# A graph-network and mixing block on one core: where two additions and one square stand in a window that four engines share

## The chip, the cores and the metric

One core of a Trainium2 chip runs the whole block; no other core takes part. The metric is the device time of one execution in microseconds. The kernel before ran three times: 2704.69 us in the median, 2702.26 to 2709.54. Names of engines: PE is TensorE (PEld its weight loads), DVE is VectorE, ACT is ScalarE, POOL is GpSimd, SP is SyncE; a "q" behind a name is that engine's sequencer.

## The reference

The input is x, 6250 nodes of 256 features, and 100,000 edges (src, dst), sorted by dst. Cut to what matters here:

```python
xn = layernorm(x)
# two graph layers: gather the rows of the edges' ends, sum them per node
def gnn_layer(x, row, col, W, b, g, beta):
    agg = segment_sum(x[col], row)                 # 100,000 gathered rows, 6250 sums
    h = (x + agg / max(deg, 1)) @ W.T + b
    return silu(layernorm(h) * g + beta)
# the mix branch on the same xn, node by node (a sequence of length 1 each)
t  = relu(batchnorm(conv(logmap0(proj(xn)), w_qkv)))
s  = conv(conv(t, w_dw), w_pw)                     # grouped: six 128 x 128 blocks
t2 = scale_by_norm(concat(t, s))
q, k, v = relu(t2.q), relu(t2.k), t2.v             # 16 groups of 32
out = (v * sum(k)) * q / (v + 1e-15)               # per group
fx = scale_by_norm(w_res @ scale_by_norm(out) + b_res)
x = x + gnn(gnn(xn)) + fx
x = x + slice_attention(layernorm(x))              # 8 heads, 64 slices
```

## The kernel before, in words

The nodes lie as 125 partitions by 50 tiles of 256 features. The program has these stages in order of time: the edges are sorted by the tile of the node that sums them (DVE, to about 340 us); **the window of layer 0**, in which the edge sums of the first graph layer and the whole mix branch run together; the rest of layer 0 (linear, layer norm, SiLU); layer 1 with the attention's first half, by a plan of ticks; and a tail. The change touches the window of layer 0 alone.

**The sums.** POOL gathers 128 rows of the table with each indirect DMA (L674): 784 chunks in 98 groups of 8, into a ring of 4 groups. Before a group goes into a slot of the ring that was used before, POOL waits for `slots_free`, which SP raises (L587) when PE has multiplied the last quad that reads the old group; SP also tells PE what has landed (`landed`, wait at L572). PE multiplies a "quad" of four chunk slots with their one-hot matrices (L1234, 8 matmul instructions a quad) into one of four banks of the accumulator memory, in turn; DVE adds the bank to the tile's sums (L1900) and frees the bank with `agg_added`. ACT makes the one-hots of 8 slots with L789 and L791, two halves ahead. There are 248 quads, two in each of 124 "halves". PE loads the slot numbers of sixteen slots ahead of every second half.

**The mix branch.** Tile t goes through "slots" that are numbered like the halves: slot i holds step k of tile t where i = 2t + k, so that each half works on several tiles at once, each in another step, and 50 tiles take 111 slots. Every engine runs its own list of steps in slot i; semaphores alone tie them. What matters of it:

- even slots, PE: step 2, the qkv matmuls of tile t (L1251, L1253), which wait among others for `rT_ready` of tile t-1 and `s_kept` of tile t-2; step 8, the transposes of o (L1262); step 10, the output matmuls (L1270).
- odd slots, PE: step 1, transposes of the input (L1281); steps 3 and 5, transposes of r and the matmuls to s (L1291, L1297, L1303).
- even slots, ACT: step 2, the copy of hT (L810); step 4, the copies of rT (L818, L819) that raise `rT_ready`; step 6, the copy of s out of the banks (L823, raises `s_kept`) and the squares of s (L825, raise `norms2_ready`); step 8, the squares of o (L830, raise `on2_ready`), which wait for `o_ready`; step 12 (L835).
- odd slots, ACT: roots of norms (L841, L845, raise `norms_ready`, `on_ready`), relu (L851), copies of oT and ft (L858, L864), squares of t (L867).
- even slots, DVE: steps 6 and 8, norms (L1910 to L1915), the next input's scale (L1919), and the products of q, k and v (L1921 to L1925).
- odd slots, DVE: steps 7, 9 and 11: factors, the division (L1930 to L1954) and o itself (L1958, raises `o_ready`), then ft (L1963).

**The order on each engine.** PE runs the half's two quads and then its slot (`window(products, mix_slot)`). ACT runs its slot and then the one-hots of two halves ahead. DVE runs the half's two additions and then its slot where the half is even, and its slot and then the two additions where it is odd (`sums_and_slot`). All three go through their lists strictly in order, so an instruction that waits holds up what stands behind it.

Of the kernel before, what the change touches and what calls it, by code (L numbers as in the profile page):

```python
# [17 lines left out]
ACT = mybir.ActivationFunctionType  # L18
AX = mybir.AxisListType

N, D = 6250, 256
# [24 lines left out]
HALVES = 2 * NSL // ROUND  # L46
# [3 lines left out]
SLOTS = 2 * (NM - 1) + 13  # L50
# [151 lines left out]
def at_slot(i, k):  # L202


    t, odd = divmod(i - k, 2)
    return t if not odd and 0 <= t < NM else None


def parity_count(t):

    return t // 2 + 1


def window(step, slot):


    for half in range(max(HALVES, SLOTS)):
        if half < HALVES:
            step(half)
        if half < SLOTS:  # L220
            slot(half)
# [8 lines left out]
def slots_of():  # L230

    return NT + LN_Z + 1
# [26 lines left out]
def gps_kernel(nc, a, out):  # L259

    ctx = ExitStack()
    with ctx:
# [3 lines left out]
        def sem(name):  # L266
            return ctx.enter_context(nc.semaphore(name))
# [24 lines left out]
        def carve(arena, at, shape, dt=F32, parts=P):  # L292

            n = 1
            for s in shape:
                n *= s
            words = n if dt in (F32, I32) else (n + 1) // 2
            v = arena[0:parts, at:at + words]
            if dt != F32:
                v = v.bitcast(dt)  # L300
            if len(shape) == 2:
                v = v.rearrange("p (a b) -> p a b", b=shape[1])
            elif len(shape) == 3:
                v = v.rearrange("p (a b c) -> p a b c", b=shape[1], c=shape[2])
            return v, at + words
# [107 lines left out]
        o_ring, o = carve(nodes_all, o, [2, 2 * D], F32, PT)  # L413
# [4 lines left out]
        junk, o = carve(nodes_all, o, [2 * CH3], F32, PT)  # L418
# [77 lines left out]
        def s(name):  # L496

            if name not in sems:
                sems[name] = sem(name)
            return sems[name]  # L500
# [199 lines left out]
        def _(act):  # L700
            ao = Order(act, s("act_order"))
# [75 lines left out]
            for l in range(2):  # L777
# [20 lines left out]
                def load_rows(t, l=l):  # L798

                    act.dma_start(hin_w[:, t % 2, :], table_d[0][:, t, :]).then_inc(s(f"hin_loaded{t % 2}"), 16)  # L800

                def mix_slot(i, l=l):
                    g = lambda t: t
                    c = lambda t, k, n=1: sm[:, t % 6, k:k + n]
                    t = at_slot(i, 2)
                    if t is not None:
                        act.wait_ge(s("hin_turned"), g(t) + 1)
                        if g(t) >= 2:
                            act.wait_ge(s("qkv_made"), g(t) - 1)
                        act.activation(hT_ring[:, 2 * (t % 2):2 * (t % 2) + 2, :], ps[:, 6, 0:2 * PT].rearrange("p (k c) -> p k c", k=2), ACT.Copy).then_inc(s("hT_ready"), 1)  # L810
                        if t + 2 < NM:
                            load_rows(t + 2)
                    t = at_slot(i, 4)
                    if t is not None:
                        act.wait_ge(s("r_turned"), g(t) + 1)
                        if g(t) >= 1:
                            act.wait_ge(s("s_made"), g(t))
                        act.activation(rT[:, 0:4, :], ps[:, 2, 0:4 * PT].rearrange("p (k c) -> p k c", k=4), ACT.Copy).then_inc(s("rT_ready"), 1)  # L818
                        act.activation(rT[:, 4:6, :], ps[:, 0:2, CH3 // 2:CH3 // 2 + PT], ACT.Copy).then_inc(s("rT_ready"), 1)  # L819
                    t = at_slot(i, 6)  # L820
                    if t is not None:
                        act.wait_ge(s("s_made"), g(t) + 1)
                        ao.link(act.activation(cat[:, t % 3, CH3:].rearrange("p (a b) -> p a b", a=2), ps[0:PT, 0:2, 0:CH3 // 2], ACT.Copy))  # L823
                        act.sem_inc(s("s_kept"), 1)
                        ao.link(act.activation(junk[:, CH3:], cat[:, t % 3, CH3:], ACT.Square, accum_out=c(t, 1)))  # L825
                        act.sem_inc(s("norms2_ready"), 1)
                    t = at_slot(i, 8)
                    if t is not None:
                        act.wait_ge(s("o_ready"), g(t) + 1)
                        ao.link(act.activation(junk[:, 0:2 * D], o_ring[:, t % 2, :], ACT.Square, accum_out=c(t, 3)))  # L830
                        act.sem_inc(s("on2_ready"), 1)
                    t = at_slot(i, 12)
                    if t is not None:
                        act.wait_ge(s("ft_kept"), g(t) + 1)
                        ao.link(act.activation(junk[:, 0:D], ft[:, t % 2, :], ACT.Square, accum_out=nf2[:, g(t):g(t) + 1]))  # L835
                        act.dma_start(mix_d[:, g(t), :], ft[:, t % 2, :]).then_inc(s(f"mix_stored{t % 2}"), 16)

                    t = at_slot(i, 7)
                    if t is not None:
                        act.wait_ge(s("norms2_clipped"), g(t) + 1)  # L840
                        act.activation(c(t, 5, 2), c(t, 5, 2), ACT.Sqrt).then_inc(s("norms_ready"), 1)  # L841
                    t = at_slot(i, 9)
                    if t is not None:
                        act.wait_ge(s("on2_clipped"), g(t) + 1)
                        act.activation(c(t, 15), c(t, 15), ACT.Sqrt).then_inc(s("on_ready"), 1)  # L845
                    t = at_slot(i, 3)
                    if t is not None:
                        act.wait_ge(s("qkv_made"), g(t) + 1)
                        if g(t) >= 3:
                            act.wait_ge(s("o_ready"), g(t) - 2)  # L850
                        ao.link(act.activation(cat[:, t % 3, 0:CH3].rearrange("p (a b) -> p a b", a=2), ps[0:PT, 0:2, 0:CH3 // 2], ACT.Relu))  # L851
                        act.sem_inc(s("relu_done"), 1)
                    t = at_slot(i, 9)
                    if t is not None:
                        act.wait_ge(s("o_turned"), g(t) + 1)
                        if g(t) >= 2:
                            act.wait_ge(s("ft_made"), g(t) - 1)
                        act.activation(oT_ring[:, 4 * (t % 2):4 * (t % 2) + 4, :], ps[:, 2, 0:4 * PT].rearrange("p (k c) -> p k c", k=4), ACT.Copy).then_inc(s("oT_ready"), 1)  # L858
                    t = at_slot(i, 11)
                    if t is not None:  # L860
                        act.wait_ge(s("ft_made"), g(t) + 1)
                        if t >= 2:
                            act.wait_ge(s(f"mix_stored{t % 2}"), 16 * parity_count(t - 2))
                        act.activation(ft[:, t % 2, :], ps[0:PT, 6, D:2 * D], ACT.Copy).then_inc(s("ft_out"), 1)  # L864
                    t = at_slot(i, 3)
                    if t is not None:
                        ao.link(act.activation(junk[:, 0:CH3], cat[:, t % 3, 0:CH3], ACT.Square, accum_out=c(t, 0)))  # L867
# [620 lines left out]
        def _(dve):  # L1488
# [381 lines left out]
            for l in range(2):  # L1870
# [12 lines left out]
                def additions(half):  # L1883
                    for q in (2 * half, 2 * half + 1):
                        addition(q)
# [199 lines left out]
                        link(dve.reciprocal(head8[:, k % 2, 2, :], head8[:, k % 2, 1, :]))  # L2085
                        dve.tensor_tensor(each, each, per_head(2).unsqueeze(3).to_broadcast([PT, 2, H // 2, G]), ALU.mult).then_inc(s("w_ready"), 1)  # L2086

                def sums_and_slot(half):

                    if half % 2 == 1 and half < SLOTS:  # L2090
                        mix_slot(half)
                    if half < HALVES:
                        additions(half)
                    if half % 2 == 0 and half < SLOTS:
                        mix_slot(half)

                if l == 0:
                    for half in range(max(HALVES, SLOTS)):
                        sums_and_slot(half)
                    dve.wait_ge(s("agg_added"), NQ)  # L2100
                    link(dve.tensor_scalar(cols[:, 3, :], acc[:, :, D], 1.0, None, ALU.max))
                    link(dve.reciprocal(rdeg[:, :], cols[:, 3, :]))
                    for i in range(slots_of()):
                        post_slot(i)
                    dve.wait_ge(s("silu_done"), NT)
                else:
                    factor_rows()
                    for tick, items in enumerate(PLAN):
                        if tick < NQ:
                            addition(tick)  # L2110
                        set_up(tick)
                        for st, k in items:
                            second_step(st, k, tick)
# [43 lines left out]
```

## Time and profile before

| | |
|---|---|
| median of 3 runs | 2704.69 us |
| the profiled execution: its own time | 2704.69 us |
| the profiled execution: span from the first to the last instruction | 2702.9 us |
| mean granted clock of PE, as a share of the full one | 0.902 |
| busy: PE / DVE / ACT / POOL | 2140.8 / 1512.6 / 1596.0 / 1533.4 us |
| gathers (L674), both layers | 1568, of 972 ns in the mean |

A busy time is the sum of an engine's instructions; it doesn't say whether anyone waited for them. The rows further down do: a bracket at the end of a row is the idle time of that engine ahead of it, and what ended it. The granted clock is 1.00 where PE runs at 2.4 GHz and 0.50 where it runs at 1.2 GHz. Window times count from the first instruction.

### The profile page before, as it was taken

The numbers are of one execution on the slowest core, as the hardware profiler recorded it, in microseconds if no ns is written. First come the engines' busy times: TensorE is split into PE (matmuls) and PEld (weight loads), VectorE is DVE, ScalarE is ACT, GpSimd is POOL, SyncE is SP. The second block draws the span as 40 slices with busy tenths as digits, with TensorE's granted clock in tenths as the row PEclk, the third lists the DMA queues.
The fourth block names the chain that finished last, engine by engine and source line by source line (L and its number), as shares of the span: only waits on it lengthen the run. The fifth ranks groups of instructions, "written<-read, shape, count | busy, mean of one in ns | idle before, by whom it ended". The sixth has DMA issues, their size and how long they took to land.

```text
span 2702.9 us, 35302 instructions
## 1 busy us (share of the span) xinstructions
PE 2140.8 (79%) x9037; PEld 1566.7 (58%) x9037; DVE 1512.6 (56%) x3581; ACT 1596.0 (59%) x3867; POOL 1533.4 (57%) x1591
## 2 busy tenths in 40 slices
PE   1377679999999999986586667787888877897799
PEld 1254257777677767765453545555556655565478
DVE  8899956677667667661158323444444444446511
ACT  5131049898889888875345556565566656565322
POOL 0000077777777777777700777777777777774000
PEclk9688769999999999998887788899899989898799
DMA  7020033444344434333352434444444444443312
GB/s 197 19 71 6 0 97 114 120 120 118 117 119 120 118 117 118 116 112 110 105 123 91 126 118 133 128 135 128 124 131 128 135 132 128 127 129 113 93 50 61
DMA packets 132041, 293.68 MB, mean 109 GB/s; under 512 B 31098, under 2 KB 76506, under 8 KB 128975
## 3 DMA queue, kind: packets, MB, share of 16 engines
q0 software_dynamic: 75584, 208.18, 26.6%
q1 hardware_dynamic: 17266, 44.84, 6.1%
q10 hardware_dynamic: 39000, 38.41, 4.7%
q8 instruction: 83, 1.36, 0.2%
q14 instruction: 108, 0.88, 0.1%
HBM read 259.31 MB, written 32.00 MB: 108 GB/s over the span
## 4 chain that ended last, share of the span: by engine, by line
POOL 52%; issue 18%; DVE 14%; PE 13%; ACT 1%; DMA 1%; DVEq 0%; ACTq 0%; SPq 0%; POOLq 0%
POOL whole L674 52%; DVE arena_a L1565 3%; PE ps L1483 3%; DVE arena_a L1566 3%; PE ps L1234 2%; PE ps L1322 1%; PE ps L1475 1%; PE ps L1056 1%; PE ps L1388 1%; DVE lnst L1594 1%; DVE arena_a L1515 1%; DVE whole L1985 1%; DMA whole<-table,arena_a 1%; DVE whole L1672 1%; DMA arena_a<-in_dst_dram 0%
## 5 line engine op out<-in xcount | busy, mean ns | idle before, releaser
L674 POOL DMA_INDIRECT whole<-table,arena_a x1568 | 1524.3, 972 | 701.4 <-issue 476.2
L1234 PE MATMUL ps<-whole 128*125 x3968 | 1016.1, 408 | 295.5 <-issue 115.3
L1234 PEld LDWEIGHTS ps<-whole 128*125 128x125 f32 x3968 | 781.9, 202 | 489.9 <-issue 363.8
L1900 DVE TENSOR_TENSOR whole<-ps,whole 125x257 f32 (+1 forms) x496 | 210.2, 424 | 915.6 <-PE ps L1234 896.4
L789 ACT ACTIVATE arena_b<-iota_row,arena_a 128x125 f32<-128x125 f32 (+1 forms) x1496 | 459.0, 387 | 84.8 <-PE ps L1234 42.4
L791 ACT ACTIVATE whole<-arena_b,ones 128x1000 f32<-128x1000 f32 (+1 forms) x248 | 279.9, 1129 | 8.1
L780 ACT ACTIVATE arena_b<-iota_row,arena_a 128x125 bf16<-128x125 f32 x488 | 153.5, 387 | 33.8 <-issue 21.8
L1954 DVE RECIPROCAL whole<-whole 125x512 f32<-125x512 f32 x50 | 167.7, 3353 | 1.7
L1253 PE MATMUL ps<-arena_b,whole 128*125 128x384 f32 x400 | 156.6, 514 | 0.0
L663 POOL IOTA whole<- 1x992 f32 x1 | 0.9, 948 | 239.3 <-DVEq L1689 239.3
L976 ACT ACTIVATE whole<-whole 125x512 f32<-125x512 f32 x50 | 31.6, 631 | 164.4 <-DVE whole L2081 164.2
L1393 PE MATMUL ps<-arena_b,whole 125*128 125x257 f32 x400 | 102.1, 400 | 12.2 <-DVE whole L2086 12.2
L1388 PE MATMUL ps<-arena_b 128*125 128x512 f32 x200 | 109.2, 672 | 0.0
L1393 PEld LDWEIGHTS ps<-arena_b,whole 125*128 125x128 f32 x400 | 79.9, 203 | 33.4 <-DVE whole L2086 18.0
L1483 PE MATMUL ps<-arena_b 128*125 128x256 f32 x400 | 94.6, 379 | 0.2 <-ACT arena_b L1033 0.2
L1270 PE MATMUL ps<-arena_b,whole 128*125 128x256 f32 x400 | 94.6, 379 | 0.0
L1253 PEld LDWEIGHTS ps<-arena_b,whole 128*125 128x125 f32 x400 | 67.5, 188 | 45.2 <-issue 18.7
L1565 DVE TENSOR_TENSOR arena_a<-arena_a 128x448 f32<-128x448 f32 (+1 forms) x127 | 81.8, 644 | 4.4
L1566 DVE TENSOR_TENSOR arena_a<-arena_a 128x448 f32<-128x448 f32 (+1 forms) x127 | 80.9, 637 | 0.0
L1483 PEld LDWEIGHTS ps<-arena_b 128*125 128x125 f32 x400 | 71.1, 188 | 9.1 <-ACT arena_b L1033 0.5
L1270 PEld LDWEIGHTS ps<-arena_b,whole 128*125 128x125 f32 x400 | 71.1, 188 | 8.6
L2138 DVE TENSOR_TENSOR whole<-ps,whole 125x256 f32<-125x256 f32 x50 | 21.2, 424 | 96.9 <-PE ps L1483 96.9
(438 smaller groups left out, 3063.8 us busy)
## 6 DMA issues: line engine op xcount, KB each, us to landing
whole<-table,arena_a POOLq DMA_INDIRECT x1568
table<-whole SPq DMA_DIRECT2D x9, 1120.0 KB
whole<-table ACTq DMA_DIRECT2D x50, 125.0 KB
mix_rows<-whole ACTq DMA_DIRECT2D x50, 125.0 KB
arena_a<-table ACTq DMA_DIRECT2D x50, 125.0 KB
arena_b<-in_x_dram ACTq DMA_DIRECT2D x50, 125.0 KB
arena_b<-mix_rows ACTq DMA_DIRECT2D x50, 125.0 KB
x_rows<-whole ACTq DMA_DIRECT2D x50, 125.0 KB
```

The lines of the kernel that those rows point to most:

```text
L674: pool.indirect_dma_start(gat[:, GRP * slot + k, 0:D], None, table[l], bass.IndirectOffsetOnAxis(ap=s_dst[:, n:n + 1], axis=0)).then_inc(s ...
L789: ins = act.activation(far[:, k, :], iota_row[:, :], ACT.Abs, bias=s_row[:, grp * GRP + k:grp * GRP + k + 1])
L791: ao.link(act.activation(onehot[:, GRP * (grp % RG):GRP * (grp % RG + 1), :], far, ACT.Relu, scale=-1.0, bias=ones[:, 0:1]))
L1234: mm = pe.matmul(ps[0:PT, banks[at % len(banks)], 0:width], onehot[:, ROUND * (r % 2) + QS * k + n, :], gat[:, bass.ds(slots[QS * k + n], ...
L1253: mm = pe.matmul(ps[0:PT, n, 0:CH3 // 2], hT_ring[:, 2 * (t % 2) + k, :], wqkv_w[:, k, cs], start=False, stop=(k == 1))
L1270: mm = pe.matmul(ps[0:PT, 6, D:2 * D], oT_ring[:, 4 * (t % 2) + j, :], wres_w[:, j, :], start=(j == 0), stop=(j == 3))
L1393: mm = pe.matmul(ps[:, j, 0:257], ffw[:, k, j // 2, j % 2 * P:(j % 2 + 1) * P], xl_ring[:, k % XL_RING, :], start=(k == 0), stop=(k == NT ...
L1483: mm = pe.matmul(ps[0:PT, 4 + t % 2, 0:D], wT_ring[:, 4 * (t % 2) + j, :], m_out[:, j, :], start=(j == 0), stop=(j == 3))
L1565: do.mark(dve.tensor_tensor(out_lo, lo, up, ALU.min))
L1566: do.mark(dve.tensor_tensor(out_up, lo, up, ALU.max))
L1900: dve.tensor_tensor(to, ps[0:PT, banks[at % len(banks)], 0:width].unsqueeze(1), to, ALU.add).then_inc(s("agg_added"), 1)
L1954: link(dve.reciprocal(ev[:, 1, :], ev[:, 0, :]))
```

## The change

Two code blocks change places. On ACT, step 8 of an even slot (the squares of o) moves from behind steps 4 and 6 to the front of them, behind step 2. On DVE, the additions of an odd half now stand ahead of its slot, as they do in an even half. Layer 1, which has its own plan, is not touched, and no instruction is added or taken away.

```diff
--- before.py
+++ after.py
@@ ACT, mix_slot @@
                         if t + 2 < NM:
                             load_rows(t + 2)
+                    t = at_slot(i, 8)
+                    if t is not None:
+                        act.wait_ge(s("o_ready"), g(t) + 1)
+                        ao.link(act.activation(junk[:, 0:2 * D], o_ring[:, t % 2, :], ACT.Square, accum_out=c(t, 3)))
+                        act.sem_inc(s("on2_ready"), 1)
                     t = at_slot(i, 4)
                     if t is not None:
                         act.wait_ge(s("r_turned"), g(t) + 1)
...
                         ao.link(act.activation(junk[:, CH3:], cat[:, t % 3, CH3:], ACT.Square, accum_out=c(t, 1)))
                         act.sem_inc(s("norms2_ready"), 1)
-                    t = at_slot(i, 8)
-                    if t is not None:
-                        act.wait_ge(s("o_ready"), g(t) + 1)
-                        ao.link(act.activation(junk[:, 0:2 * D], o_ring[:, t % 2, :], ACT.Square, accum_out=c(t, 3)))
-                        act.sem_inc(s("on2_ready"), 1)
@@ DVE @@
-                def sums_and_slot(half):
-
-                    if half % 2 == 1 and half < SLOTS:
-                        mix_slot(half)
-                    if half < HALVES:
-                        additions(half)
-                    if half % 2 == 0 and half < SLOTS:
-                        mix_slot(half)
-
                 if l == 0:
-                    for half in range(max(HALVES, SLOTS)):
-                        sums_and_slot(half)
+                    window(additions, mix_slot)
```

On DVE, at the border between an even slot and the odd half behind it, the first place where o is made: the addition is L1900, the even slot ends with L1925, the odd slot begins with L1930.

```order
 L1925 TENSOR_TENSOR whole<-whole 125x512 [waits dve_order]
-L1930 RECIPROCAL sm<-sm 125x1 [waits dve_order,norms_ready]
+L1900 REGISTER_ALU [waits dve_order,agg_added,agg_made]
+L1900 REGISTER_ALU
+L1900 ISA
+L1900 TENSOR_TENSOR whole<-ps,whole 125x257
+L1900 REGISTER_ALU [waits agg_made,agg_added]
+L1900 REGISTER_ALU
+L1900 ISA
+L1900 TENSOR_TENSOR whole<-ps,whole 125x257
+L1930 RECIPROCAL sm<-sm 125x1 [waits norms_ready]
```

The two additions, with their waits for PE's products (`agg_made`), now stand ahead of the whole odd slot; its last instruction but one is L1958, which raises `o_ready`.

On ACT, one even slot of the window before (L810 is step 2, L818 and L819 step 4, L823 and L825 step 6, L830 step 8):

```order
326 L810 ACTIVATE whole<-ps 128x250 [waits act_order,qkv_made,hin_turned]
327 L800 DMA whole<-table 125x256
328 L818 ACTIVATE whole<-ps 128x500 [waits s_made,r_turned]
329 L819 ACTIVATE whole<-ps 128x250
330 L823 ACTIVATE whole<-ps 125x768 [waits s_made]
331 L825 ACTIVATE whole,sm<-whole 125x768 [waits act_order]
332 L830 ACTIVATE whole,sm<-whole 125x512 [waits act_order,o_ready]
```

The same slot of the changed kernel, where the lines have moved by five or six (L816 is the square of o, L823 and L824 copy rT, L828 and L830 are the copy and the squares of s):

```order
326 L810 ACTIVATE whole<-ps 128x250 [waits act_order,qkv_made,hin_turned]
327 L800 DMA whole<-table 125x256
328 L816 ACTIVATE whole,sm<-whole 125x512 [waits o_ready]
329 L823 ACTIVATE whole<-ps 128x500 [waits act_order,s_made,r_turned]
330 L824 ACTIVATE whole<-ps 128x250
331 L828 ACTIVATE whole<-ps 125x768 [waits s_made]
332 L830 ACTIVATE whole,sm<-whole 125x768 [waits act_order]
```

The square, and its wait for `o_ready`, moved from the end of the slot to a place ahead of both copies out of the banks. Line numbers in the rest of the text are those of the kernel before.

## Rows read from the trace of the kernel before

**Rows 1.** The page: the chain of work that ended last, shares by engine.

```profile
POOL 52%; issue 18%; DVE 14%; PE 13%; ACT 1%; DMA 1%; DVEq 0%; ACTq 0%; SPq 0%; POOLq 0%
```

**Rows 2.** Waits of POOL, 340 to 1420 us: waiter, releaser, us in total, times, longest.

```profile
POOL whole L674 <- SPq L587: 2.8, 2, 2.5
```

**Rows 3.** Timeline of POOL, first and last gather of layer 0: start us, us, instruction.

```profile
341.60 1.11 POOL L674 DMA_INDIRECT whole<-table,arena_a  x1 [93.81 <-DVEq L1829]
...
1351.89 0.95 POOL L674 DMA_INDIRECT whole<-table,arena_a  x1 [0.30 <-issue]
```

**Rows 4.** Timeline of PE: starts of slots 6 and 100.

```profile
418.24 0.37 PE L1251 MATMUL ps<-arena_b,ones 3*125 3x384 bf16 x1
...
1173.08 2.00 PE L1234 MATMUL ps<-whole 128*125 x8 [1.41 <-SPq L572]
1175.01 0.37 PE L1251 MATMUL ps<-arena_b,ones 3*125 3x384 bf16 x1
```

**Rows 5.** Busy us (instructions) of PE, PEld, DVE, ACT, POOL; PE's clock, DMA share, GB/s.

```profile
400.00:1180.00 780.00, 740.46 (x3568) 563.78 (x3567) 535.85 (x1283) 674.13 (x1687) 596.02 (x605) 0.99 0.40 118
```

**Rows 6.** Waits of PE, 400 to 1180 us.

```profile
PE ps L1234 <- DVE whole L1900: 11.8, 34, 0.4
```

**Rows 7.** Timeline of PE, DVE and ACT, one turn from 605 to 623 us.

```profile
606.75 3.64 PE L1234 MATMUL ps<-whole 128*125 x16
612.91 3.73 PE L1234 MATMUL ps<-whole 128*125 x16 [0.35 <-DVE whole L1900]
616.58 0.37 PE L1251 MATMUL ps<-arena_b,ones 3*125 3x384 bf16 x1
622.21 4.02 PE L1234 MATMUL ps<-whole 128*125 x16
...
605.64 0.16 DVE L1930 RECIPROCAL sm<-sm 125x1 f32<-125x1 f32 x1 [0.36 <-ACT sm L841]
611.25 0.75 DVE L1958 SCALAR_TENSOR_TENSOR whole<-whole,sm 125x512 f32<-125x512 f32 x1
617.37 0.14 DVE L1910 TENSOR_SCALAR sm<-sm 125x1 f32<-125x1 f32 x1
621.12 0.17 DVE L1930 RECIPROCAL sm<-sm 125x1 f32<-125x1 f32 x1 [0.30 <-ACT sm L841]
...
612.60 0.59 ACT L818 ACTIVATE whole<-ps 128x500 f32<-128x500 f32 x1 [0.26 <-PE ps L1303]
613.34 0.82 ACT L823 ACTIVATE whole<-ps 125x768 f32<-125x768 f32 x1
615.33 0.63 ACT L830 ACTIVATE whole<-whole 125x512 f32<-125x512 f32 x1
616.18 0.42 ACT L835 ACTIVATE whole<-whole 125x256 f32<-125x256 f32 x1
620.76 0.20 ACT L841 ACTIVATE sm<-sm 125x2 f32<-125x2 f32 x1
```

**Rows 8.** Timeline of PE: products behind two longer gaps.

```profile
728.26 3.79 PE L1234 MATMUL ps<-whole 128*125 x8 [3.64 <-SPq L572]
...
1152.55 5.41 PE L1234 MATMUL ps<-whole 128*125 x16 [4.54 <-SPq L572]
```

**Rows 9.** As rows 5, in stretches of 2 us behind the first gap.

```profile
728.00:730.00 2.00, 1.74 (x4) 1.46 (x5) 0.00 (x0) 1.97 (x6) 1.70 (x2) 0.50 0.52 159
730.00:732.00 2.00, 2.00 (x6) 1.06 (x5) 0.00 (x0) 0.35 (x1) 1.39 (x3) 0.50 0.32 90
732.00:734.00 2.00, 2.00 (x5) 1.12 (x5) 1.51 (x7) 0.30 (x2) 1.48 (x2) 0.63 0.43 127
734.00:736.00 2.00, 2.00 (x7) 0.94 (x6) 1.90 (x4) 0.00 (x0) 1.61 (x2) 1.00 0.34 90
```

**Rows 10.** Timeline of PE and DVE: the window's last two quads, the last addition.

```profile
1358.04 5.44 PE L1234 MATMUL ps<-whole 128*125 x16 [7.95 <-issue]
...
1363.86 0.42 DVE L1900 TENSOR_TENSOR whole<-ps,whole 125x257 f32 x1 [1.31 <-PE ps L1234]
```

## Prediction, as written before the result was known

> **What bounds the kernel now.** I read the chain of work that ended last first: 52% of it is one line of POOL, L674, the gathers, and PE has 13% [rows 1]. Then the waits of POOL in layer 0: once started it waits for the ring of gathered rows (SPq L587) only 2.8 us in all [rows 2]. Its first gather starts at 341.60, its last ends at 1351.89 + 0.95 = 1352.84 [rows 3]: 1011.2 us for 784 gathers, 1.290 us each. The sums take 124 halves, so two halves (one even, one odd, from here on "a turn", one node tile of the mix branch) use 784 / 62 = 12.65 gathers, or 16.3 us. The start of the even slots' first matmul (L1251) confirms that pace: slot 6 at 418.24, slot 100 at 1175.01, 47 turns, 16.10 us each [rows 4]. So a turn is paced by the gathers, but barely: over 400 to 1180 us PE is busy 740 of 780 us at a clock of 0.99 and ACT 674 [rows 5]. A loop of dependences that takes longer than 16.3 us a turn will show in full; one that stays below costs nothing.
>
> **The change, part by part.** No instruction is added or removed; DVE's and ACT's instructions change places, PE's, POOL's and SP's do not.
>
> DVE, gain. In an odd half the mix slot stood ahead of the two additions, and now stands behind them. The profile puts 34 short waits of PE ahead of the even halves' products down to such an addition, 11.8 us [rows 6, 7]. But a quad waits only for the addition four quads back, which in an even half is one of the even half before; the gap falls where PE loads the next sixteen slot numbers, in every second half. So the gain is nothing to 11.8 us, and I take nothing; the gathers would swallow it anyway.
>
> DVE, cost. The odd slot makes o (L1930 to L1958, ending in the increment of o_ready). Before, it started at 605.64, 1.1 us ahead of the odd half's products (606.75), since it waited only for norms [rows 7]. Now it waits until both odd quads are multiplied and added. What that takes is read from an even half, where the additions already stand ahead: products start at 612.91, DVE begins its slot at 617.37, so 4.46 us [rows 7]. The chain itself takes 611.25 + 0.75 - 605.64 = 6.36 us [rows 7]. o_ready now comes 10.8 us after the odd products start, where it came 5.25 us after.
>
> ACT. The square of o (slot 8) waited for o_ready behind rT (L818, L819) and the copy of s (L823); now it stands ahead of them. Queued behind the waiting square are exactly those two, and the even slot's first matmul on PE, L1251, waits for both: rT of tile t-1 and s of tile t-2 are made by ACT in the same slot in which PE starts tile t. Before, rT began at 612.60 and s was out at 613.34 + 0.82 = 614.16, 2.4 us ahead of 616.58, when PE came to L1251: hidden. Now the path from o_ready is the square, 615.33 to 616.06, with the next instruction at 616.18 (0.85 us), rT to the start of the s copy (613.34 - 612.60 = 0.74), the s copy (0.82): 2.41 us [rows 7]. Two handovers between engines lie in it (DVE to ACT, ACT to PE); from L841's end at 620.96 to the L1930 that it releases at 621.12 it is 0.16, so 0.32 for both.
>
> PE closes the loop: from L1251 to the next odd products, 616.58 to 622.21, 5.63 us [rows 7]. In it stand the transposes of o and the output matmuls, and the odd products come behind them.
>
> The new loop: 4.46 + 6.36 + 2.41 + 0.32 + 5.63 = 19.2 us a turn against 16.10. PE gets from the odd products to L1251 in 616.58 - 606.75 = 9.8 us, and the loop's other parts take 13.55, so PE stands still 3.7 us in each turn, always at the same place. The other input of DVE's odd slot has room: from ACT's s copy to the end of L841 it took 620.96 - 613.34 = 7.6 us, and after the change the s copy stands 4.46 + 6.36 + 0.16 + 0.85 + 0.74 = 12.6 us into the turn, so L841 is done at 20.2, while DVE has added the next odd quads at 19.2 + 4.46 = 23.7. The extra turn length makes the ring fill, and POOL will wait for it.
>
> **What the idle time does to PE's clock.** Nothing in the trace of before shows such a gap in every turn, but it shows single ones. After the wait of 3.64 us the granted clock reads 0.50, 0.50 and 0.63 in three stretches of 2 us and then 1.00: 1.2 GHz to about 733.5 us, and 2.4 GHz again [rows 9]. The first quad took 3.79 us where one behind a short wait takes 2.00 [rows 4, 8], and the work from 728.26 to 733.5 took twice as long as it would have, so 2.6 us are lost. After the wait of 4.54 us two quads took 5.41 us instead of 3.73, 1.7 lost [rows 7, 8]. The slowed work would be L1251 to L1270, all of it on the loop. From below the price is 0 a turn (no fall), from these rows 1.7 to 2.6; I take 2.0, nearer to the second, whose gap is the longer one. A turn is then 21.2 us, and PE then works without a break for some 15 us, in the course of which the full clock came back behind the gap of rows 9.
>
> The Trainium skill ("TensorE: Matmul & The Clock Gate", HAM oscillation) describes a loop whose wait recurs in every pass and restarts each pass at the low clock. The trace agrees for single gaps; no row of before has them in a series in this stretch. By the page every turn pays, which is the sum below; if its rule did not hold here, it would be the second case.
>
> **The sum.** The coupling starts with slot 8 and PE's first matmul of slot 100 is the last of its kind: 47 turns x (21.2 - 16.10) = 239.7 us. Behind slot 100 comes a stretch that the gathers pace, 1175.01 to 1363.86 (the last addition) before [rows 4, 10]. There something is given back: before, PE was waiting for landed rows, so POOL was 5.2 us past what PE needed (1352.84 to 1358.04) [rows 3, 10]; after, the ring of four groups of eight gathers (10.3 us a group) stands between half full and full. That is 10 to 26 us of gathers already issued; I take 17. Everything behind the window (the rest of layer 0, layer 1, the tail) moves as a block. Own time 2702.9 of span and 1.8 around it is 2704.7, which is also the median of the three runs: 2704.7 + 239.7 - 17 = 2927.4 us.
>
> **Rivals.**
> (1) The loop closes, but the clock holds. For it: PE had 95% busy time here, and a wait of 1.41 us left the first quad behind it at 2.00 us [rows 4]. Against it: both longer gaps, of 3.64 and 4.54 us, about as long as this one. Then 47 x (19.2 - 16.1) - 17 = +129: 2833 us.
> (2) Not slower. The square's wait ends before PE needs rT, because additions and slot fit side by side and the gathers still pace the turn. Decided at a turn of 16.3 us: the loop above would have to be 2.9 us shorter than its rows. What speaks for it: the upper bound of DVE's gain above, and POOL is 76% busy and waits for nothing now. Price: 0, at best -11.8 us: 2693 to 2705 us. The Trainium skill ("Perfetto Trace Analysis", Identifying the Most-Contended Engine) would look at the engine with the highest occupancy, PE here, and take its gaps away, which is what the DVE edit does; by that the time is the lower end, 2693. The trace already speaks against the page's use here, since POOL and not PE is what the chain runs through.
> (3) The low clock lasts. If each gap keeps PE at 1.2 GHz through the even slot and the odd products (5.63 + 3.64 us double) a turn is 28.5 us: 47 x 12.4 - 17 = +566, 3270 us. For it: no row shows the clock under a gap that recurs in every turn, and the mean over the whole span is only 0.902. Against it: behind the gap of rows 9 the clock returned within 6 us of work.
> That the change does nothing isn't a case of its own; it is in (2).
>
> **How the numbers follow.** Forecast 70%, (1) 19%, (2) 7%, (3) 4%. The forecast's own bounds: the clock's 1.7 to 2.6 gives turns of 20.9 to 21.8 us, and with the give-back of 10 to 26 that is +200 to +258: 2905 to 2963 us, its own range. I stop at 2960, and the range goes down to take in (1): 2815 to 2960. Under 0.3% (8 us) a measurement cannot tell this kernel from itself. (2) splits into 3% faster by more than that and 4% within it; slower 93%.
>
> **What would show it.** In the profile after: POOL waiting for the ring (SPq L587) in layer 0 for over 150 us in place of 2.8; its last gather at about 1565; PE idle nearly 4 us ahead of each L1251 and the start of L1251 every 21 us; ACT waiting for DVE's L1958 ahead of the square of o; no PE waits for L1900; mean clock about 0.85 between 450 and 1400 us; the layers behind unchanged in length. Wrong if L1251 still starts every 16 us (case 2), if the gap is there at a clock near 1.0 (case 1), or if the gap is not ahead of L1251 but elsewhere.

## The result and the profile after

The changed kernel takes 2907.01 us in the median of 4 runs (2904.99 to 2909.01), the kernel before 2707.11 in the same comparison: a ratio of 1.074, 95% interval 1.0722 to 1.076. It is 200 us slower. The forecast was 2927 us, with a range of 2815 to 2960.

The page's chain, for [rows 1]. POOL has lost half of its share, and the lines of the predicted loop have come in: DVE's division and o (L1954, L1958), ACT's square of o (L816 in the changed kernel), rT (L823) and the copy of s (L828).

```profile
PE 32%; POOL 26%; DVE 23%; issue 11%; ACT 5%; DMA 1%; DVEq 0%; ACTq 0%; SPq 0%; POOLq 0%
POOL whole L674 26%; PE ps L1234 9%; PE ps L1253 8%; DVE whole L1954 5%; DVE arena_a L1565 3%; PE ps L1483 3%; PE ps L1270 3%; DVE arena_a L1566 3%; PE ps L1322 2%; PE ps L1251 1%; DVE whole L1958 1%; ACT whole L816 1%; ACT whole L828 1%; ACT whole L823 1%; PE ps L1388 1%
```

The waits of the changed kernel: the first two rows from 340 to 1600 us, the other two from 450 to 1380. The columns are those of [rows 2].

```profile
POOL whole L674 <- SPq L587: 222.5, 47, 10.5
PE ps L1251 <- ACTq L829: 164.9, 47, 3.9
...
ACT whole L816 <- DVE whole L1958: 231.8, 45, 5.5
PE ps L1234 <- issue: 15.0, 44, 0.4
```

POOL waited 2.8 us for the ring [rows 2] and now waits 222.5. PE stands ahead of L1251 in 47 turns, 164.9 us in all, for L829, which is the increment of `s_kept` behind the copy of s. ACT stands ahead of the square of o. The last row answers to [rows 6]: the short waits of 0.34 us ahead of the even halves are still there, 44 of them in 45 turns, only no longer put down to DVE's additions.

One turn in the timeline, for [rows 7] and [rows 4] (PE, then DVE, then ACT; start us, us, instruction, idle time ahead of it):

```profile
418.66 0.37 PE L1251 MATMUL ps<-arena_b,ones 3*125 3x384 bf16 x1
...
807.28 0.34 PE L1251 MATMUL ps<-arena_b,ones 3*125 3x384 bf16 x1 [3.50 <-ACTq L829]
807.56 1.95 PE L1253 MATMUL ps<-arena_b,whole 128*125 128x384 f32 x4
809.94 2.56 PE L1253 MATMUL ps<-arena_b,whole 128*125 128x384 f32 x4
814.49 3.64 PE L1234 MATMUL ps<-whole 128*125 x16
820.65 3.74 PE L1234 MATMUL ps<-whole 128*125 x16 [0.34 <-issue]
827.88 0.34 PE L1251 MATMUL ps<-arena_b,ones 3*125 3x384 bf16 x1 [3.50 <-ACTq L829]
...
1387.30 0.34 PE L1251 MATMUL ps<-arena_b,ones 3*125 3x384 bf16 x1 [3.51 <-ACTq L829]
...
803.86 0.75 DVE L1958 SCALAR_TENSOR_TENSOR whole<-whole,sm 125x512 f32<-125x512 f32 x1
818.86 0.15 DVE L1930 RECIPROCAL sm<-sm 125x1 f32<-125x1 f32 x1
824.46 0.75 DVE L1958 SCALAR_TENSOR_TENSOR whole<-whole,sm 125x512 f32<-125x512 f32 x1
...
804.64 0.63 ACT L816 ACTIVATE whole<-whole 125x512 f32<-125x512 f32 x1 [5.17 <-DVE whole L1958]
805.53 0.59 ACT L823 ACTIVATE whole<-ps 128x500 f32<-128x500 f32 x1 [0.17 <-ACT whole L816]
806.28 0.82 ACT L828 ACTIVATE whole<-ps 125x768 f32<-125x768 f32 x1
```

The loop can be read off: odd products at 814.49, DVE's odd slot at 818.86 (4.37 us), o at 825.21 (6.35), and from o at 804.61 over the square, rT and the copy of s to L1251 at 807.28 (2.67), then 7.21 us to the next odd products. That is 20.60 us, and L1251 starts every 20.60 us. The two groups of multiplications L1253 take 1.95 and 2.56 us where they took 1.55 each, as in this row of the kernel before:

```profile
616.88 1.55 PE L1253 MATMUL ps<-arena_b,whole 128*125 128x384 f32 x4
```

The clock behind the gap, for [rows 9], in stretches of 2 us:

```profile
806.00:808.00 2.00, 0.72 (x3) 0.44 (x4) 0.07 (x1) 1.88 (x5) 1.57 (x2) 1.00 0.31 94
808.00:810.00 2.00, 2.00 (x6) 0.60 (x4) 1.67 (x7) 1.53 (x7) 1.39 (x3) 0.65 0.37 114
810.00:812.00 2.00, 2.00 (x4) 1.09 (x4) 1.54 (x3) 1.97 (x7) 1.70 (x2) 0.50 0.59 161
812.00:814.00 2.00, 2.00 (x12) 1.66 (x11) 0.00 (x0) 1.71 (x4) 1.39 (x3) 1.00 0.31 96
```

The clock reads 1.00 up to 808, falls some 1.3 us after PE has begun to work again (807.28), and is back at 812. Over the whole stretch (for [rows 5]) the mean is 0.91, and the window ends with the last addition at 1565.42 (for [rows 10]):

```profile
450.00:1380.00 930.00, 756.41 (x3317) 547.80 (x3315) 502.96 (x1214) 629.60 (x1573) 554.84 (x568) 0.91 0.32 93
...
1553.21 0.95 POOL L674 DMA_INDIRECT whole<-table,arena_a  x1 [0.30 <-issue]
...
1565.42 0.43 DVE L1900 TENSOR_TENSOR whole<-ps,whole 125x257 f32 x1 [1.31 <-PE ps L1234]
```

So the window is 1565.42 - 1363.86 = 201.6 us longer. Of that, 47 turns from slot 6 (418.66) to slot 100 (1387.30) have 20.61 us each instead of 16.10, which is 212 us; the stretch behind slot 100 has shrunk from 188.9 to 178.1 us, 10.7 given back by rows that lay in the ring already. What lies behind the window took 1339 us before and 1345.5 in this profiled execution; the code there is the same, the lag between the two executions wanders up and down behind the window before it ends at 208 us, and the medians, 199.9 us apart, don't have the 6 us. They lie within the spread of before's runs (2702 to 2714).

### The profile page after: what moved, and what is told of

Read it like the earlier page. It is cut to its first block, busy times and chain, and to the rows that moved or that the text cites. A ratio compares the mean times of both kernels' runs of the same rounds, so it can differ in the third digit from the quotient of the medians.

```text
span 2910.9 us, 35251 instructions
## 1 busy us (share of the span) xinstructions
PE 2211.4 (76%) x9037; PEld 1591.1 (55%) x9037; DVE 1510.5 (52%) x3581; ACT 1597.5 (55%) x3867; POOL 1526.8 (52%) x1591
## 4 chain that ended last, share of the span: by engine, by line
PE 32%; POOL 26%; DVE 23%; issue 11%; ACT 5%; DMA 1%; DVEq 0%; ACTq 0%; SPq 0%; POOLq 0%
POOL whole L674 26%; PE ps L1234 9%; PE ps L1253 8%; DVE whole L1954 5%; DVE arena_a L1565 3%; PE ps L1483 3%; PE ps L1270 3%; DVE arena_a L1566 3%; PE ps L1322 2%; PE ps L1251 1%; DVE whole L1958 1%; ACT whole L816 1%; ACT whole L828 1%; ACT whole L823 1%; PE ps L1388 1%
## 5 line engine op out<-in xcount | busy, mean ns | idle before, releaser
L1234 PE MATMUL ps<-whole 128*125 x3968 | 999.7, 404 | 260.1 <-SPq L572 99.4
L1234 PEld LDWEIGHTS ps<-whole 128*125 128x125 f32 x3968 | 773.2, 199 | 445.8 <-issue 322.7
L1900 DVE TENSOR_TENSOR whole<-ps,whole 125x257 f32 (+1 forms) x496 | 210.3, 424 | 1037.7 <-PE ps L1234 1012.4
L1253 PE MATMUL ps<-arena_b,whole 128*125 128x384 f32 x400 | 225.8, 704 | 0.0
L1251 PE MATMUL ps<-arena_b,ones 3*125 3x384 bf16 x100 | 46.4, 464 | 164.9 <-ACTq L829 164.9
L816 ACT ACTIVATE whole<-whole 125x512 f32<-125x512 f32 x50 | 31.6, 631 | 251.2 <-DVE whole L1958 251.2
L1954 DVE RECIPROCAL whole<-whole 125x512 f32<-125x512 f32 x50 | 167.7, 3353 | 1.7
L1251 PEld LDWEIGHTS ps<-arena_b,ones 3*125 3x125 bf16 x100 | 15.3, 153 | 233.7 <-issue 233.7
L1253 PEld LDWEIGHTS ps<-arena_b,whole 128*125 128x125 f32 x400 | 92.1, 255 | 70.2 <-issue 57.8
L976 ACT ACTIVATE whole<-whole 125x512 f32<-125x512 f32 x50 | 31.6, 632 | 162.2 <-DVE whole L2081 162.1
```

What stands on the lines that cost most here:

```text
L1234: mm = pe.matmul(ps[0:PT, banks[at % len(banks)], 0:width], onehot[:, ROUND * (r % 2) + QS * k + n, :], gat[:, bass.ds(slots[QS * k + n], ...
L1253: mm = pe.matmul(ps[0:PT, n, 0:CH3 // 2], hT_ring[:, 2 * (t % 2) + k, :], wqkv_w[:, k, cs], start=False, stop=(k == 1))
L1900: dve.tensor_tensor(to, ps[0:PT, banks[at % len(banks)], 0:width].unsqueeze(1), to, ALU.add).then_inc(s("agg_added"), 1)
L1954: link(dve.reciprocal(ev[:, 1, :], ev[:, 0, :]))
```

## The experiments

Two theories were open. The loop: the loss needs both edits, since only together do they close a circle through DVE's odd slot, ACT's square, rT, the copy of s and PE. Against it: one edit carries the loss alone, or ACT's load does. The second question was how much of a turn is the clock. "Turn" below is the mean distance of the first matmul of slots 6 and 100, over 47.

**DVE's edit alone.** The changed kernel with ACT's block back in its old place (here and in the next cut the first line stands for the whole block, and the comments are added):

```diff
-                    t = at_slot(i, 8)        # the square of o, ahead of step 4
+                    t = at_slot(i, 8)        # behind step 6, as before
```

> The changed kernel with ACT's old order: only DVE's additions stand ahead of the odd slot. Theory (closed loop): the loss needs both edits, since with the square of o at the end of ACT's slot nothing that PE waits for at L1251 stands behind o_ready. o_ready comes about 10.7 us into the turn, PE wants o for its transposes at 13.3, so PE doesn't wait; ACT loses up to 2.3 us a turn of its slack. Expected 2700 to 2730 us, L1251 every 16.1 to 16.4 us. Rival (the additions' place alone carries the loss): 2890 us or more.

2710.8 us against 2709.0, ratio 1.0009 (0.9995 to 1.0022); turn 16.08. The additions' place alone is worth nothing in either direction, within 0.2%. ACT does wait for o, as the waits from 450 to 1150 us show, but behind it stands nothing that PE needs soon:

```profile
ACT whole L830 <- DVE whole L1958: 31.1, 41, 2.6
PE ps L1234 <- SPq L572: 19.4, 14, 3.5
```

**ACT's edit alone.** The kernel before with the square ahead of rT and s:

```diff
+                    t = at_slot(i, 8)        # the square of o, ahead of step 4
-                    t = at_slot(i, 8)        # behind step 6
```

> The kernel before with ACT's new order alone: the square of o ahead of rT and the copy of s, DVE's odd slot still ahead of its additions. Theory (closed loop): o_ready comes 5.25 us into the turn, the square, rT and the copy of s end at about 8.0 and PE reaches L1251 at 9.8, so nothing waits: 2700 to 2712 us. Rival (ACT's order alone carries the loss): 2890 us or more.

2708.7 against 2709.0, ratio 0.9999 (0.9986 to 1.0011); turn 16.11. Each edit is free, both together cost 200 us.

**The gap filled.** Work that nobody reads, in the gap alone (`keep_busy` multiplies the identity by four identities side by side, 512 columns, here three times):

```diff
                     t = at_slot(i, 2)
+                    if t is not None and t >= 3:
+                        pe.wait_ge(s("agg_added"), 2 * i - 1)
+                        keep_busy(SUM_BANKS[0][(2 * i + 2) % 4], 3)
                     if t is not None:
                         pe.wait_ge(s("hT_ready"), g(t) + 1)
```

> The changed kernel, and PE runs three matmuls of 512 columns (identity times identity, about 2.6 us at the full clock, read by nobody) into the sums' next free bank in the gap ahead of L1251, from slot 8 on. The data and the waits of the rest stay. Theory (1.6 us of the turn is the fallen clock): the gap shrinks from 3.5 to 0.9 us, the clock stays at 1.0, L1251 to the next odd products takes 5.6 us again where it took 7.2, the turn is 19.0 us, and the time falls by 47 x 1.6 = 75 us to about 2832. Rival (the clock is a symptom, and the loop's own steps take 20.6 us): 2907 us, unchanged.

2832.7 us, ratio 1.046 (1.0439 to 1.048). The turn is 18.93 us. L1254 is L1251 of the other kernels:

```profile
808.26 2.74 PE L1085 MATMUL ps<-ident 128*128 128x512 f32 x6
811.83 0.34 PE L1254 MATMUL ps<-arena_b,ones 3*125 3x384 bf16 x1 [0.83 <-ACTq L829]
812.10 1.55 PE L1256 MATMUL ps<-arena_b,whole 128*125 128x384 f32 x4
817.44 3.63 PE L1234 MATMUL ps<-whole 128*125 x16
...
500.00:1300.00 800.00, 745.47 (x3364) 536.73 (x3365) 474.35 (x1137) 584.62 (x1472) 516.82 (x530) 1.00 0.35 101
```

PE does 2.74 us more in each turn and the kernel is 74 us faster for it. From L1254 to the odd products it takes 5.61 us, the mean clock is 1.00. So 20.61 - 18.93 = 1.68 us of a turn in the mean were the clock, and 18.93 - 16.10 = 2.83 us the loop itself. In the turn shown the clock is 7.21 - 5.61 = 1.60 us; a few turns of about 22 us, in which it was low for longer, lift the mean.

**DVE's division made cheap.** The mix branch's reciprocal (3.35 us) becomes a copy, so the division is left out:

```diff
-                        link(dve.reciprocal(ev[:, 1, :], ev[:, 0, :]))
+                        link(dve.tensor_copy(ev[:, 1, :], ev[:, 0, :]))
```

> The changed kernel with DVE's reciprocal of 512 elements a row (L1954, 3.35 us) replaced by a copy (about 0.4 us); the division of the mix branch is left out so. Theory (DVE's odd slot is on the loop): the turn loses 2.9 us and, since the gap ahead of L1251 shrinks to about 0.6, the 1.6 us of the clock too: 20.6 - 4.5 = 16.1, below the gathers' 16.3, so the time is that of the kernel before, 2700 to 2725 us. Rival (DVE's slot is not on the path, the wait at L1251 comes from ACT's load): under 20 us of 200 come back, 2890 us.

2710.7 us against 2709.0, ratio 0.9998 (0.9987 to 1.0009); turn 16.11. 2.9 us less on DVE return all 200 us, the clock's part with them: the loop is now 18.93 - 2.9 = 16.0 us, and POOL waits for the ring as little as before (2.4 us in the window). That shows DVE's slot on the loop. It also shows that a loop of 16.0 us costs nothing, though only just: PE still stands some 0.7 us a turn ahead of L1251.

**The square between rT and the copy of s.**

```diff
                         act.activation(rT[:, 4:6, :], ps[:, 0:2, CH3 // 2:CH3 // 2 + PT], ACT.Copy).then_inc(s("rT_ready"), 1)
+                    t = at_slot(i, 8)        # the square of o
...
                     t = at_slot(i, 6)        # the copy of s
```

> The changed kernel with the square of o one place further back, behind rT and ahead of the copy of s. Theory (PE waits at L1251 for both, so the last of the two counts): rT's 0.75 us leave the path, the gap ahead of L1251 falls from 3.5 to 2.75 us; the turn is 19.9 us if the clock still falls in every turn (time 2872 us) and 18.3 if it never does (2797 us); I expect 2872. Rival (rT alone is what PE waits for, the copy of s is hidden): no gap is left at L1251 and the time is 2700 to 2725 us.

2837.9 us, ratio 1.0488 (1.0468 to 1.0507): 133 us of loss, two thirds of the 200, remain with rT early, so the copy of s alone holds PE, too. But I had expected 2872; the turn is 19.16 us, between my two figures of 18.3 and 19.9. The clock falls in 30 of the 47 turns only. Here it falls in the first turn and the third, and not in the second:

```profile
913.39 0.34 PE L1251 MATMUL ps<-arena_b,ones 3*125 3x384 bf16 x1 [2.72 <-ACTq L829]
913.66 2.17 PE L1253 MATMUL ps<-arena_b,whole 128*125 128x384 f32 x4
...
933.18 0.34 PE L1251 MATMUL ps<-arena_b,ones 3*125 3x384 bf16 x1 [2.69 <-ACTq L829]
933.45 1.55 PE L1253 MATMUL ps<-arena_b,whole 128*125 128x384 f32 x4
...
951.40 0.34 PE L1251 MATMUL ps<-arena_b,ones 3*125 3x384 bf16 x1 [2.73 <-ACTq L829]
```

The turn with the fall takes 933.18 - 913.39 = 19.79 us and the one without 951.40 - 933.18 = 18.22. The two differ by 1.57 us, about what a fall costs in the changed kernel (1.60).

**The square twice, in either kernel.**

```diff
                         ao.link(act.activation(junk[:, 0:2 * D], o_ring[:, t % 2, :], ACT.Square, accum_out=c(t, 3)))
+                        ao.link(act.activation(junk[:, 0:2 * D], o_ring[:, t % 2, :], ACT.Square, accum_out=c(t, 3)))
```

In the changed kernel:

> The changed kernel with the square of o done twice. Theory (the square is on the loop): each turn gets 0.85 us longer, 47 x 0.85 = 40 us: 2947 us. Rival (ACT has room and the square hides in it): within 5 us of 2907.

In the kernel before:

> The kernel before with the square of o done twice. Theory (in the old order nobody on the path waits for what stands behind the square, and the gathers set the turn of 16.1 us, of which ACT uses 14): 2703 to 2718 us. Rival (ACT's load is what bounds the window, and any microsecond on it counts): 2749 us.

Before: 2712.1 against 2704.5, ratio 1.0024 (1.0013 to 1.0034). That is some 7 us where a loaded ACT would have cost 40, and they are not in the window, whose turn is unchanged at 16.10. ACT has room for it there. After: 2971.4 us, ratio 1.0974 (1.0949 to 1.0999), 64 us more than the changed kernel, where 40 were expected; the turn went from 20.61 to 21.86. The square is on the loop, but something else grew with it.

**The same filler in the kernel before**, three matmuls ahead of L1251, where there is no gap:

> The kernel before with the same three matmuls ahead of L1251 as in the filled version of the changed kernel. Theory (PE has only what the gathers leave it, 16.1 - 15.4 us a turn, and no gap there): the turn is 9.8 + 2.6 + 5.6 = 18.0 us, 47 x 1.9 = 89 us more less some 10 of gathers given back: 2790 us at a clock near 1.0. Rival (filler is free wherever it stands, so its gain in the changed kernel says nothing of a gap): 2705 to 2720 us.

2781.2 us, ratio 1.0275 (1.0255 to 1.0295), turn 17.95. The same work that made the changed kernel 74 us faster makes this one 77 us slower. PE has no room of 2.7 us a turn here, and a turn that passes the gathers' 16.1 us is paid in full (47 x 1.85 = 87 us, less some 10 given back behind slot 100).

**The square twice, with the gap filled**, to see what had grown:

> The changed kernel with the square of o done twice and the three matmuls in the gap. The doubled square alone had cost 64 us where its own 0.82 us times 47 is 39. Theory (the rest, 26 us, is the clock, which stays low longer behind a gap of 4.3 us than behind one of 3.5): with the gap filled, the second square costs its 39 us only, over 2833 us: 2872 us. Rival (a second square costs more on the loop than its row shows, 1.4 us a turn): 2897 us.

2896.0 us, ratio 1.0692 (1.0654 to 1.073): the rival's figure. But in the trace the gap is not closed, and the clock falls in 19 of the 47 turns (L1255 is L1251 here):

```profile
922.91 0.34 PE L1255 MATMUL ps<-arena_b,ones 3*125 3x384 bf16 x1 [1.68 <-ACTq L830]
923.18 2.28 PE L1257 MATMUL ps<-arena_b,whole 128*125 128x384 f32 x4
...
944.26 0.34 PE L1255 MATMUL ps<-arena_b,ones 3*125 3x384 bf16 x1 [1.68 <-ACTq L830]
944.53 1.56 PE L1257 MATMUL ps<-arena_b,whole 128*125 128x384 f32 x4
...
500.00:1300.00 800.00, 719.90 (x3128) 508.42 (x3127) 437.35 (x1053) 571.72 (x1444) 478.22 (x489) 0.96 0.32 94
```

So the same was run with four matmuls in the place of three:

> The changed kernel with the square of o done twice and four matmuls in the gap. With three, a gap of 1.7 us was left, the mean clock between 500 and 1300 us was 0.96, the turn 20.33 us and the time 2896. Theory (the 24 us over the expected 2872 were the clock, which still fell in part of the turns): with a gap of 0.8 us the clock stays at 1.00, the turn is 18.93 + 0.85 = 19.78 us and the time 2873. Rival (the second square costs 1.4 us a turn by itself): unchanged, 2896 us.

2862.4 us, ratio 1.0575 (1.0549 to 1.06), turn 19.69, mean clock 1.00. A fourth useless matmul takes 34 us off, and the rival falls. The second square costs 19.69 - 18.93 = 0.76 us a turn, its own length (the two squares start 0.75 us apart); of the 1.25 us by which the doubled square had made the turn longer, 0.49 were the clock, which costs 21.86 - 19.69 = 2.17 us behind a gap of 4.3 us against 1.68 behind one of 3.5.

**One matmul in the gap.**

> The changed kernel with one matmul of 512 columns (0.9 us) in the gap in place of three. The gap left is about 2.6 us. From the version with the square between rT and the copy of s, whose gap of 2.7 us let the clock fall in only part of the turns (mean 0.94 against 0.91), theory: the loop's length without the clock stays 19.0 us and a part of the 1.6 us remains, 0.6 to 1.1 us a turn: 2860 to 2885 us. Rival (any work in the gap holds the clock): 2833 us. Rival (work of 0.9 us changes nothing): 2907 us.

2908.3 us, ratio 1.0742 (1.0703 to 1.0781), turn 20.61: nothing came back. The last rival holds and my figure of 2860 to 2885 was wrong.

```profile
931.69 0.34 PE L1254 MATMUL ps<-arena_b,ones 3*125 3x384 bf16 x1 [2.64 <-ACTq L829]
```

The gap left is 2.64 us, about that of the square in between (2.72), where the clock had fallen in part of the turns and cost 1.0 us in the mean; here it falls in every turn from slot 8 on and costs the whole 1.68.

**The square in between, with the gap filled** by two matmuls:

> The changed kernel with the square between rT and the copy of s, and two matmuls in the gap of 2.7 us. Theory: without the clock's fall the turn is that of the filled changed kernel less rT's 0.75 us, 18.2 us, and the time 2833 - 35 = 2798. If the clock still falls in part of the turns the time lies up to 40 us above. Rival (the copy of rT's place on ACT is worth nothing, and the 69 us between this order and the changed kernel were all the clock): 2833 us.

2789.3 us, ratio 1.0311 (1.0289 to 1.0333), turn 18.16. Against the filled changed kernel it is 0.77 us less, rT's length on ACT. The 69 us between this order and the changed kernel were 0.77 us of loop and 0.68 us of clock a turn.

All turns together, in us:

| kernel | turn | of it clock | time |
|---|---|---|---|
| before; either edit alone; before with the square twice; changed with a cheap division | 16.1 | not on the turn, which the gathers set | 2705 to 2712 |
| before, filled | 17.95 | none | 2781 |
| square in between, filled | 18.16 | none | 2789 |
| square in between | 19.16 | 1.00 | 2838 |
| changed, filled | 18.93 | none | 2833 |
| changed | 20.61 | 1.68 | 2907 |
| square twice, filled by four / by three | 19.69 / 20.33 | none / 0.64 | 2862 / 2896 |
| square twice | 21.86 | 2.17 | 2971 |

"Clock" is the turn less that of the filled version of the same order (for the square twice, the one filled by four).

## Why the prediction came out as it did, step by step

- **Gathers set the turn before, and 16.3 us is the point from which a loop counts.** Borne out from both sides: a loop of 16.0 us costs nothing (cheap division), and a turn of 17.95 us costs 77 us (the filled kernel before). No run places the point closer.
- **DVE's gain: nothing.** Right; the rival's 11.8 us were never there. The short waits are in the changed kernel too, with "issue" as releaser.
- **The loop's parts.** Predicted 4.46, 6.36, 2.73 with both handovers, 5.63; measured 4.37, 6.35, 2.67 and, with the gap filled, 5.61. Their sum was to be 19.2; the measured parts add up to 19.00, and the mean turn without the clock is 18.93. So 0.27 us a turn of the miss are the loop's.
- **The clock.** The direction was right, the term was mis-sized: 2.0 us a turn predicted, 1.68 measured. The 2.0 lay between two prices from single gaps, 2.6 and 1.7 us, and the second alone was the right one. What set the two apart stands in the trace of before, and the prediction did not use it:

```profile
726.00:728.00 2.00, 0.00 (x0) 0.00 (x0) 0.00 (x0) 1.65 (x7) 1.39 (x3) 0.66 0.40 118
1152.00:1154.00 2.00, 1.45 (x5) 1.28 (x6) 0.00 (x0) 1.65 (x8) 1.62 (x2) 0.83 0.42 113
```

At the first gap the clock had fallen while PE was still idle, ahead of 728.26, and all of the low stretch behind it was paid by work. At the second PE began at 1152.55 and the clock fell at about 1153.3. In the changed kernel, too, it falls behind PE's start in most turns, by 1.3 us in the turn shown and by 0 to 1.6 us in others, and the price is the second one. The mean clock of 0.85 did not follow from the prediction's own term: 2.0 us lost at half speed are 4 us low in a turn of 21.2, a mean of 0.91, which is what the profile shows. The rule of the Trainium skill ("TensorE: Matmul & The Clock Gate", HAM oscillation), that a wait in every pass brings the low clock in every pass, agrees with this case: at a gap of 3.5 us every turn from slot 8 on paid. The first rival (the clock holds; the paragraph on the clock calls it "the second case") falls. Its 2833 us are within a microsecond of the kernel with the gap filled, 2832.7, which is that case made by hand; that they agree so closely is luck, as its loop was 0.27 us a turn too long (13 us) and its give-back too large, which cancels in part.

- **47 turns.** Right. 47 x (21.2 - 20.61) = 28 us is what the turn was put too long.
- **The give-back.** 17 us predicted, 10.7 measured: mis-sized by 6 us the other way. 28 - 6 = 22 us too much by the profile; by the medians the forecast rise of 222.7 us stands against 199.9, 23 too much.
- **Signs.** POOL's wait for the ring came out at 222.5 us (over 150 was said), its last gather ended at 1554 (1565), ACT's wait for L1958 and the gap ahead of L1251 (3.50 us, "nearly 4" was said) stand where they were put. That no PE waits for L1900 came true by name, but for one wait; the same short waits are there under another.
- **The rival of no loss**, whose lower end came from the Trainium skill's rule that the engine with the highest occupancy is to be optimized first ("Perfetto Trace Analysis", Identifying the Most-Contended Engine), falls with the result itself. The gain is not there either where no loss covers it: with DVE's edit alone, which takes DVE's odd slot out of PE's way, the kernel takes 2711 us and not 2693.

What stays open is the clock in the short gaps. A gap of 2.64 us behind one filler matmul costs 1.68 us a turn in the mean, one of 2.72 behind real work 1.00, one of 1.7 behind three filler matmuls 0.64. These are means over turns of two kinds: a turn in which the clock falls is about 1.6 us longer (a few, in which it is low for longer, about 3), and the others pay nothing. What differs is their number, 46, 30 and 19 of 47. The length of the gap alone does not set that number, and no run tells what does.

## What to carry to other kernels

Where several in-order engines are tied by semaphores and one of them paces the rest, look for the circle that an edit closes, not for the engine that it unloads: add up the stretches once round, from the rows, and compare the sum with the pace. Two reorderings that each measure as nothing can cost 7% together; test them one at a time and both. An instruction that waits for a late result does not belong ahead of copies that another engine waits for.

## What was not expected of the hardware

Useless matmuls in a recurring gap of TensorE paid for themselves: 2.7 us of them a turn took 74 us off, as they brought the clock from a mean of 0.91 to 1.00. It is not enough to fill some of the gap: 1.0 us of work gave back nothing (2908 us against 2907), and gaps of 1.7 to 2.7 us, recurring every 19 to 21 us, still let the clock fall in 19 to 46 of 47 turns. Such a fall is mostly not seen in the gap itself: in the turn shown of the changed kernel the clock read 1.00 when PE began again and fell 1.3 us later, so the place to look is the work behind the gap.
